# Node numbers by one-hot products in place of lookup tables in memory, in a four-layer graph network

## Chip, cores and metric

One core of one Trainium2 chip. The metric is the device time of one execution in microseconds (us). The kernel is one program; the engines named here are PE (TensorE), DVE (VectorE), ACT (ScalarE), GpSimd (POOL in the rows) and SP, which issues direct transfers.

## What is computed

50000 nodes with 128 features, 25000 edges `src`, `dst`, the edges sorted by `dst`. Four blocks follow each other; each normalizes the rows, runs a graph network on them and adds the result to `x`.

```python
edge_index = jnp.stack([src, dst])
h = jnp.maximum(_layernorm(x, axis=-1), 0.0)
x = x + L0(h, edge_index, W, b)             # 3 rounds: relu(A_norm (h W) + b)
h = jnp.maximum(_layernorm(x, axis=-1), 0.0)
x = x + L1(h, edge_attr_128, src, dst, ...) # 3 hops of attention, softmax over the edges of a receiver
h = jnp.maximum(_layernorm(x, axis=-1), 0.0)
x = x + L2(h, edge_index, edge_type_4, edge_weight, ...)  # 2 rounds, 4 relations
h = jnp.maximum(_layernorm(x, axis=-1), 0.0)
x = x + L3(h, edge_index, ...)              # 5 rounds of h + sum of neighbours, 2 products, batch norm
```

In the first block each row is scaled by `dis = rsqrt(1 + in-degree)`.

## The kernel before

The edges, padded to 25088 = 49 windows of 512, are the frame of all passes. A node that receives edges is stored at the slot of its last edge, so that a running sum over the edges of a window gives the sum of a receiver at the slot of its row. The other slots below 25088 (a receiver's earlier edges, and the padding) are holes, filled with nodes that receive nothing; the rest of these nodes lie from 25088 on. So each node gets a new number, and the rows of `x` are moved once at the start and back at the end. `perm` holds the new number of each node, `src` the new number of each edge's sender. Every pass gathers with `src` and runs windows in pairs: window w of the edges, and window w of the plain nodes.

The start of the program, which the change touches, runs in blocks with a barrier between them:

- `constants`: identity, triangle, ones; fills the table `TAB` in memory (75008 pairs) with -1.
- `edge_lists`: loads the lists as 49 lines of 512, marks where a receiver goes on (`keep`, `next_l`), counts edges per receiver by a scan, and turns lines into columns of 128 by transposes. 196 columns of 128 edges (`TILES`).
- `place_receivers`: 196 indirect transfers on GpSimd, each writing 128 pairs (slot, in-degree) to `TAB` at the receiver's number (L431). The slots of holes are noted behind position N of the same table.
- `renumber`: loads the table on 125 partitions, numbers the nodes without edges by a scan, and writes three lists to memory.
- `fill_holes`: 196 indirect lookups in `TAB` (L536) find the hole of each plain node; DVE puts them together, SP stores `PERM` and loads `perm` and the in-degrees; then 196 indirect lookups in `PERM` (L541) give `src`.
- `permute_input`: 98 windows of 512 rows of `x`. SP loads one (ring of 6), DVE measures and ACT applies the layernorm (x and h side by side, 1 KB per row), and GpSimd scatters each window by four indirect transfers to `XH` (L683): 392 in all.

Then the three `gcn_pass` calls, whose gathers are L693, and the later passes. The layernorm is spread over helpers. `ln_measure` takes for a pair of windows eight `bn_stats` (L582) and six operations on 128x8 (L588 to L596; L593 is the only tensor_scalar among them), `ln_factors` four more (L610 to L615), ACT a square root and eight activations (L623).

Each engine works through its own program in order; semaphores tie them together. `link` makes an operation on DVE wait for the one before it. Most blocks have no planner: what is written first runs first.

Of the kernel before, what the change touches and what calls it, by code (L numbers as in the profile page):

```python
# [27 lines left out]
HP, HC = 125, N // 125  # L28
LOOK = N + ES - (ES - E)
TABLE = 75008  # L30
TILE_COUNT = 68
HALF = (EW + 1) // 2
assert EW == PW == 49 and PLAIN_TAIL * J + (PW - 1) * WIN == N - ES and HP * HC == N and LOOK <= TABLE
# [60 lines left out]
def build(nc, a, out):  # L94
# [3 lines left out]
    with ctx:  # L98
# [10 lines left out]
        m.TAB = dram("TAB", [TABLE, 2])  # L109
        m.IDP = dram("IDP", [N])  # L110
        m.FIX = dram("FIX", [N], I32)
        m.PERM = dram("PERM", [N, 1], I32)
# [35 lines left out]
        place_receivers(nc, m)  # L148
        renumber(nc, m)
        fill_holes(nc, m)  # L150
        permute_input(nc, m)
# [25 lines left out]
def constants(nc, m):  # L177
    empty = m.pool[:, 0:TABLE * 2 // P]
    with semaphores(nc, "const", "z made neg tab fill") as s, nc.Block() as block:
# [14 lines left out]
        def _(v):  # L194
            nc.vector.memset(empty, -1.0).then_inc(s["fill"], 1)
# [13 lines left out]
        @block.sync  # L209
        def _(sp):  # L210
            sp.wait_ge(s["fill"], 1)
            sp.dma_start(m.TAB.rearrange("(p c) t -> p (c t)", p=P), empty).then_inc(s["tab"], 16)
            sp.wait_ge(s["tab"], 16)
# [52 lines left out]
def edge_lists(nc, m):  # L266
# [10 lines left out]
    place_i = m.pool[:, 25 * WIN:25 * WIN + TILES].bitcast(I32)  # L277
    pair = m.pool[:, 26 * WIN:27 * WIN].rearrange("p (c t) -> p c t", t=2)[:, 0:TILES, :]
    src_old = m.pool[:, 27 * WIN:27 * WIN + TILES].bitcast(I32)
    m.place_i, m.pair, m.src_old = place_i, pair, src_old  # L280
# [4 lines left out]
    with semaphores(nc, "prep", "fill ld kp d pe kept st io tws iota a vp pv dg") as s, nc.Block() as block:  # L285
        @block.sync
        def _(sp):
# [16 lines left out]
            sp.dma_start(m.keep[:], bc(m.KP.rearrange("(o c) -> o c", o=1), [P, KEEP])).then_inc(s["kp"], 16)  # L304
            sp.wait_ge(s["dg"], 1)
# [9 lines left out]
            sp.wait_ge(s["tws"], 6 * 16)  # L315

        @block.gpsimd
        def _(pool):
            nc.gpsimd.iota(pair[:, :, 0:1], pattern=[[P, TILES], [1, 1]], base=0, channel_multiplier=1,
                           allow_small_or_imprecise_dtypes=True).then_inc(s["iota"], 1)  # L320

        @block.vector
        def _(v):
# [22 lines left out]
            link(nc.vector.tensor_scalar(valid, dst, 0.0, None, ALU.is_ge))  # L346
            link(nc.vector.tensor_tensor(hole, m.next_l[0:EW, :], valid, ALU.mult))
# [8 lines left out]
            link(nc.vector.tensor_scalar(place, inc, base[0:EW, 0:1], float(N), ALU.add, ALU.add))  # L356
            link(nc.vector.tensor_tensor(place, place, hole, ALU.subtract))
            link(nc.vector.tensor_tensor(place, place, dst, ALU.subtract))
            link(nc.vector.tensor_tensor(place, place, m.next_l[0:EW, :], ALU.mult))
            link(nc.vector.tensor_tensor(place, place, dst, ALU.add))  # L360
            link(nc.vector.scalar_tensor_tensor(out=place, in0=place, scalar=-SKIP, in1=valid, op0=ALU.add, op1=ALU.mult))
            link(nc.vector.tensor_scalar(place, place, SKIP, None, ALU.add))
# [26 lines left out]
            columns(place_i.rearrange("p (w j) -> p j w", j=J), m.ps[0])  # L389
            link(nc.vector.tensor_scalar(m.ends[:].rearrange("p (w j) -> p j w", j=J), m.ps[6][:, 0:TILES].rearrange("p (j w) -> p j w", j=J),  # L390
                                         -1.0, 1.0, ALU.mult, ALU.add))
            columns(src_old.rearrange("p (w j) -> p j w", j=J), m.ps[3])
            v.wait_ge(s["iota"], 1)
            link(nc.vector.tensor_copy(pair[:, :, 1:2].rearrange("p (w j) t -> p j (w t)", j=J),
# [14 lines left out]
        def _(pe):  # L409
# [8 lines left out]
            for bank, x in ((m.ps[0], place), (m.ps[3], srcf), (m.ps[4], length), (m.ps[6], m.next_l)):  # L418
# [5 lines left out]
def place_receivers(nc, m):  # L424


# [1441 lines left out]
```

## Time and profile before

| what | us |
|---|---|
| median of 3 runs (7215.59 to 7216.06) | 7215.9 |
| profiled execution, device time | 7228.7 |
| its span | 7227.0 |
| PE busy | 4134.5 |
| DVE busy | 4411.4 |
| ACT busy | 2944.0 |
| GpSimd busy | 3827.3 |
| mean granted clock of PE | 0.909 |

The busy times are spread over stages with different limits, so their sums say little: a stage is read by who waits for whom in it. For GpSimd a row of an indirect transfer is the time in which the engine writes the transfer's descriptors; the data lands later.

### The profile page before, as it was taken

How to read it: one execution, taken by the hardware profiler on the slowest of the kernel's cores; microseconds unless marked ns; L12 is line 12 of the kernel's file. 1: busy time of each engine (PE TensorE's matmuls, PEld its weight loads, DVE VectorE, ACT ScalarE, POOL GpSimd, SP SyncE). 2: the span in 40 equal slices, each digit the busy share in tenths (PEclk: the TensorE clock that was granted, in tenths of full speed). 3: DMA queues.
4: the chain of work that ended last, by engine and by line, in shares of the span. 5: the costliest groups of instructions: out<-in, count | busy, mean ns of one | idle time of the engine just before them, and what ended most of it. 6: DMA issues, size and time to landing. Idle time of an engine off the chain costs nothing. (4 is left out here: it accounts for less than half of the span.)

```text
span 7227.0 us, 74322 instructions
## 1 busy us (share of the span) xinstructions
PE 4134.5 (57%) x19965; PEld 2596.0 (36%) x20061; DVE 4411.4 (61%) x8574; ACT 2944.0 (41%) x5898; POOL 3827.3 (53%) x3932
## 2 busy tenths in 40 slices
PE   0000000188766978889479899768686776878000
PEld 0000000176654434344247666444444443444000
DVE  2000022277799576676965589788787777878443
ACT  0000033244444434344543245437676676867000
POOL 5677677676643735536035444470716436171677
PEclk9999999999988999999689999998999999999555
DMA  1000044497798535455555477667666675767444
GB/s 48 10 1 2 27 148 149 152 314 248 244 291 268 159 103 149 109 145 134 152 164 151 152 232 246 204 205 238 206 226 210 200 234 184 252 207 226 150 153 147
DMA packets 1094584, 1236.35 MB, mean 171 GB/s; under 512 B 167725, under 2 KB 700109, under 8 KB 1094048
## 3 DMA queue, kind: packets, MB, share of 16 engines
q1 hardware_dynamic: 805110, 782.02, 33.7%
q0 software_dynamic: 141120, 282.98, 15.0%
q10 hardware_dynamic: 147946, 166.58, 6.5%
q8 instruction: 174, 2.85, 0.2%
q14 instruction: 234, 1.92, 0.1%
HBM read 729.67 MB, written 501.42 MB: 170 GB/s over the span
## 5 line engine op out<-in xcount | busy, mean ns | idle before, releaser
L693 POOL DMA_INDIRECT pool<-HA,src x1568 | 1519.1, 969 | 1681.2 <-POOLq L57 1082.9
L90 PE MATMUL ps<-ident,pool 128*128 128x128 f32 (+1 forms) x5684 | 894.1, 286 | 1649.6 <-DMA pool<-XH 1080.8
L90 PEld LDWEIGHTS ps<-ident,pool 128*128 128x128 f32 (+1 forms) x5684 | 683.8, 146 | 2191.1 <-issue 1885.5
L700 DVE TENSOR_TENSOR_SCAN ps<-keep,ps 128x512 f32<-128x512 bf16 x392 | 506.3, 1292 | 526.2 <-ACT ps L1601 271.4
L582 DVE BATCH_NORM_STATS2 wide<-pool 128x6 f32<-128x128 f32 x1372 | 284.6, 279 | 621.1 <-DMA pool<-in_x_dram 619.0
L693 POOL DMA_INDIRECT pool<-HB,src x392 | 406.7, 1038 | 470.9 <-PE ps L1338 176.6
L623 ACT ACTIVATE pool<-pool,wide 128x128 f32<-128x128 f32 x1372 | 548.8, 480 | 237.5 <-DVE wide L615 230.0
L693 POOL DMA_INDIRECT pool<-HC,src_c x392 | 381.4, 973 | 418.7 <-POOLq L57 299.9
L1773 PE MATMUL ps<-pool,w_sb 128*128 128x512 f32 x980 | 516.9, 611 | 66.6 <-DMA w_sb<-in_L_gnn_W_dram 48.7
L1818 POOL DMA_INDIRECT pool<-XZ,perm x392 | 385.2, 983 | 299.5 <-PEq L1806 180.3
L683 POOL DMA_INDIRECT XH<-pool,perm x392 | 380.1, 970 | 160.1 <-issue 106.0
L1309 PE MATMUL ps<-pool 128*128 128x512 f32 x784 | 403.3, 597 | 36.4 <-DVE pool L700 31.4
L1389 DVE TENSOR_TENSOR pool<-pool,ps 128x512 f32<-128x512 f32 x392 | 266.3, 680 | 256.8 <-DMA XH<-pool,perm 173.2
L1757 ACT ACTIVATE pool<-pool,shift,scale 128x512 f32<-128x512 f32 x490 | 394.5, 805 | 47.4 <-DMA pool<-Z 37.2
L602 ACT ACTIVATE wide<-wide 128x8 f32<-128x8 f32 (+1 forms) x196 | 39.2, 200 | 858.3 <-DVE wide L596 852.0
L1790 DVE BATCH_NORM_STATS2 stats<-pool 128x6 f32<-128x512 f32 x490 | 339.3, 693 | 73.3 <-ACT pool L1763 64.6
L1780 PEld LDWEIGHTS ps<-ident,pool 128*128 128x128 f32 x1960 | 244.3, 141 | 253.1 <-issue 138.1
L1601 ACT ACTIVATE ps<-ps,shift,scale 128x512 f32<-128x512 f32 x392 | 287.3, 758 | 109.9 <-PE ps L90 87.7
L1796 DVE COPY pool<-ps 128x512 f32<-128x512 f32 x490 | 329.4, 674 | 0.0
L1568 PE MATMUL ps<-pool,w_sb 128*128 128x512 f32 (+1 forms) x490 | 291.9, 681 | 25.9 <-ACT pool L1616 25.7
L1763 ACT ACTIVATE pool<-ps 128x512 f32<-128x512 f32 x490 | 290.5, 593 | 9.5 <-PE ps L1773 6.9
L1780 PE MATMUL ps<-ident,pool 128*128 128x128 f32 x1960 | 292.5, 273 | 0.0
(262 smaller groups left out, 9752.4 us busy)
## 6 DMA issues: line engine op xcount, KB each, us to landing
pool<-HA SPq DMA_DIRECT2D x728, 256.0 KB, 2.7
HA<-pool SPq DMA_DIRECT2D x388, 256.0 KB, 2.6
HA<-pool ACTq DMA_DIRECT2D x340, 256.0 KB, 2.9
Z<-pool SPq DMA_DIRECT2D x240, 256.0 KB
pool<-Z SPq DMA_DIRECT2D x240, 256.0 KB
pool<-XH SPq DMA_DIRECT2D x194, 256.0 KB, 5.1
HB<-pool ACTq DMA_DIRECT2D x194, 256.0 KB, 3.3
pool<-HB SPq DMA_DIRECT2D x194, 256.0 KB, 4.5
```

The lines of the kernel that those rows point to most:

```text
L90: t = nc.tensor.transpose(out[:, j * p:(j + 1) * p], tile[:p, j * P:(j + 1) * P], ident[:p, :p])
L623: r = nc.scalar.activation(y[:p, j, :], x[:p, j, :], ACT.Relu, bias=m.lnnb[q % 2][:p, c:c + 1], scale=m.lnrs[q % 2][:p, c:c + 1])
L683: pool.indirect_dma_start(out=m.XH, out_offset=bass.IndirectOffsetOnAxis(ap=m.perm[:p, w * J + j:w * J + j + 1], axis=0), in_=xh[u][:p, j, ...
L693: pool.indirect_dma_start(out=out[:, j, :], out_offset=None, in_=table, in_offset=bass.IndirectOffsetOnAxis(ap=cols[:, w * J + j:w * J + j ...
L700: return nc.vector.tensor_tensor_scan(out, m.keep[:, w * WIN:(w + 1) * WIN], x, 0.0 if before is None else before[:, WIN - 1:WIN], ALU.mul ...
L1309: nc.tensor.matmul(bM[w % 2][:], w4[r], mr[r], start=(r == 0), stop=(r == J - 1), skip_group_check=True).then_inc(s["mm"], 1)
L1757: nc.scalar.activation(act_t[i % 3][:, 0:c], x[:, 0:c], ACT.Relu, bias=m.shift[:], scale=m.scale[:]).then_inc(s["a"], 1)
L1773: nc.tensor.matmul(bS[i % 4][:, 0:c], m.w_sb[:], act_t[i % 3][:, 0:c], start=True, stop=True).then_inc(s["pz"], 1)
L1780: x = nc.tensor.transpose(bY[k % 4][:p, j * P:(j + 1) * P], yT[k % 4][:, j * p:(j + 1) * p], m.ident[:])
L1790: nc.vector.bn_stats(m.stats[:, w * 6:w * 6 + 6], yT[i % 4][:, 0:c]).then_inc(s["bs"], 1)
L1796: nc.vector.tensor_copy(ho[k % RO][:p], bY[k % 4][:p]).then_inc(s["hv"], 1)
L1818: pool.indirect_dma_start(out=xz[u][:p, j, :], out_offset=None, in_=m.XZ, in_offset=bass.IndirectOffsetOnAxis(ap=m.perm[:p, w * J + j:w * ...
```

## The change

`place_receivers`, `renumber`, `fill_holes` and `permute_input` go, with the table `TAB`, and one block, `arrange`, takes their place. A node from 25088 on now keeps its number, unless it receives edges: then its row is at the slot of its last edge, and its own number becomes a hole. A hole below 25088 that is no end of a receiver is one as before. The k-th node below 25088 that receives nothing goes to the k-th hole.

Numbers are split in two parts, `high * 128 + low` (`split`, by adding and taking away a large constant). A table of 392 x 128 numbers then is a matrix, and a set of writes to it is a sum of products of two one-hot matrices, 128 edges at a time. A lookup is a product that picks a row by the high part, and a sum over the row times a one-hot of the low part. `arrange` has four loops over the 49 windows in DVE's program:

- `count` (loop A): two comparisons per column of 128 edges, 128 and 392 wide, bf16; PE adds up a product in one bank.
- `vacant` (loop B): three per column, 128, 196 and 196 wide, the latter two with two pointer scalars.
- `choose` and `picked` (loop C), two groups of 98 rows: per window two comparisons of 512 columns on 98 partitions, 8 products on PE, and four multiply-and-sum operations of 256 columns from PSUM with an accumulator output.
- the same with four groups (loop D): four comparisons, 16 products, four sums; its result is `src`.

The rows of `x` are read in another way. GpSimd gathers `x[dst]` for each edge slot (196 transfers), so that receivers come by their slots without a new number, and SP loads the rows from 25088 on. Both are normalized in pairs and stored by SP. After loop C the rows below 25088 are loaded, normalized, and scattered by 196 transfers to their holes (receivers are out of bounds and skipped). A layernorm step (`ln_step`) stands after every third window in loops A to C and after every second in D. The three loops hold 16 steps each; after C comes one more, one stands between C and D, and D has 25. A step's factors are made in the step after it. A last block loads `perm`.

```diff
@@ constants @@
-            nc.vector.memset(empty, -1.0).then_inc(s["fill"], 1)
...
-            sp.dma_start(m.TAB.rearrange("(p c) t -> p (c t)", p=P), empty).then_inc(s["tab"], 16)
@@ edge_lists @@
-            nc.gpsimd.iota(pair[:, :, 0:1], pattern=[[P, TILES], [1, 1]], base=0, channel_multiplier=1,
+            nc.gpsimd.iota(count_e, pattern=[[1, WIN]], base=0, channel_multiplier=WIN,
...
-            link(nc.vector.tensor_scalar(place, inc, base[0:EW, 0:1], float(N), ALU.add, ALU.add))
+            link(nc.vector.tensor_scalar(place, inc, base[0:EW, 0:1], 1000.0, ALU.add, ALU.add))
             link(nc.vector.tensor_tensor(place, place, hole, ALU.subtract))
...
+            link(nc.vector.tensor_tensor(place, place, hole, ALU.mult))
+            link(nc.vector.tensor_scalar(place, place, -1000.0, None, ALU.add))
+            v.wait_ge(s["iota"], 1)
+            link(nc.vector.tensor_tensor(count_e, count_e, dst, ALU.subtract))
+            link(nc.vector.tensor_tensor(count_e, count_e, m.next_l[0:EW, :], ALU.mult))
+            link(nc.vector.tensor_tensor(count_e, count_e, dst, ALU.add))
+            split(v, nc, link, srcf, P, shi, None, t2, TILES)
+            nc.vector.tensor_copy(shi16, shi).then_inc(s["hi"], 1)
...
+            for x, bank in ((c_dst, m.ps[0]), (c_src, m.ps[3]), (c_len, m.ps[4]), (c_ke, m.ps[7]), (c_val, m.ps[1])):
+                columns(x.rearrange("p (w j) -> p j w", j=J), bank)
@@ place_receivers, renumber, fill_holes, permute_input: removed @@
@@ new @@
+def split(v, nc, link, x, radix, high, low, tmp, centre):
+    link(nc.vector.tensor_scalar(tmp, x, 1.0 / radix, (1 - radix) / (2.0 * radix), ALU.mult, ALU.add))
+    link(nc.vector.tensor_scalar(tmp, tmp, ROUND, None, ALU.add))
+    link(nc.vector.tensor_scalar(high, tmp, -ROUND, None, ALU.add))
+    if low is not None:
+        link(nc.vector.scalar_tensor_tensor(out=low, in0=high, scalar=-float(radix), in1=x, op0=ALU.mult, op1=ALU.add))
+    if centre:
+        link(nc.vector.tensor_scalar(high, high, -float(centre), None, ALU.add))
+
+def arrange(nc, m):
+    RE, RZ, RH = 5, 7, 7
+    GROUP, GROUPS = 98, 4
...
+        @block.sync
+        def _(sp):
+            def load(z):
+                u = z % RZ
+                after(sp, fz[u], 16 * len(range(u, min(z, PW), RZ)))
+                after(sp, sc[u], 16 * J * len([y for y in range(u, z, RZ) if y >= PW]))
+                if z < PW:
+                    p = parts(EW + z)
+                    sp.dma_start(zb[u][:p, :, 0:P], quads(m.a["x"], ES + z * WIN, p)).then_inc(lz[u], 16)
+                else:
+                    sp.dma_start(zb[u][:, :, 0:P], lanes(m.a["x"], (z - PW) * WIN)).then_inc(lz[u], 16)
+            def store(q):
+                p = parts(EW + q)
+                sp.wait_ge(s["no"], q + 1)
+                sp.dma_start(lanes(m.XH, q * WIN), xe[q % RE]).then_inc(se[q % RE], 16)
+                sp.dma_start(quads(m.XH, ES + q * WIN, p), zb[q % RZ][:p]).then_inc(fz[q % RZ], 16)
+            for z in range(5):
+                load(z)
+            for q in range(EW):
+                if q == 15:
+                    sp.wait_ge(s["kq"], 1)
+                    sp.dma_start(m.KHI.rearrange("(h c l) -> c h l", h=2, l=P), krow.rearrange("c (h l) -> c h l", h=2)).then_inc(s["kd"], 16)
+                    sp.wait_ge(s["kd"], 16)
+                    sp.dma_start(line, bc(m.KHI.rearrange("(o c) -> o c", o=1), [GROUP, ES])).then_inc(s["kb"], 16)
+                store(q)
+                load(q + 5)
+            sp.wait_ge(s["ot"], EW)
+            sp.dma_start(line, bc(m.SHI.rearrange("(o c) -> o c", o=1), [GROUP, ES])).then_inc(s["sb"], 16)
+            for z in range(EW + 5, PW + EW):
+                load(z)
...
+        @block.gpsimd
+        def _(pool):
...
+            for w in range(EW):
+                u = w % RE
+                after(pool, se[u], w // RE * 16)
+                for j in range(J):
+                    c = w * J + j
+                    pool.indirect_dma_start(
+                        out=xe[u][:, j, 0:P], out_offset=None, in_=m.a["x"],
+                        in_offset=bass.IndirectOffsetOnAxis(ap=idx_d[:, c:c + 1], axis=0)).then_inc(ge[u], 16)
...
+            pool.wait_ge(s["sx"], 1)
+            for v in range(EW):
+                z = PW + v
+                pool.wait_ge(s["no"], EW + v // 2 + 1)
+                for j in range(J):
+                    c = v * J + j
+                    pool.indirect_dma_start(
+                        out=m.XH, out_offset=bass.IndirectOffsetOnAxis(ap=idx_s[:, c:c + 1], axis=0),
+                        in_=zb[z % RZ][:, j, :], in_offset=None, bounds_check=N - 1, oob_is_err=False).then_inc(sc[z % RZ], 16)
...
+        @block.tensor
...
+            def look(w, first, table, groups):
+                for h in range(2):
+                    k = 2 * (first + w) + h
+                    pe.wait_ge(s["ot"], first + w + 1)
+                    after(pe, s["sl"], k - 3)
+                    for jj in range(2):
+                        for g in range(groups):
+                            x = nc.tensor.matmul(m.ps[k % 4][:, jj * 256:(jj + 1) * 256], sel[(first + w) % 2][g][:, (2 * h + jj) * P:(2 * h + jj + 1) * P],
+                                                 table[:, g, :], start=(g == 0), stop=(g == groups - 1), skip_group_check=True)
+                    x.then_inc(s["pl"], 1)
...
+        @block.vector
...
+            def count(w):
+                for c in range(w * J, (w + 1) * J):
+                    after(v, s["hm"], c - RH + 1)
+                    nc.vector.tensor_scalar(lo1[c % RH], m.iota2[:, 0:P], dlo[:, c:c + 1], None, ALU.is_equal)
+                    nc.vector.tensor_scalar(hi1[c % RH], m.iotac, res1[:, c:c + 1], None, ALU.is_equal).then_inc(s["oh"], 1)
+
+            def vacant(w):
+                for c in range(w * J, (w + 1) * J):
+                    if c < RH:
+                        v.wait_ge(s["hm"], TILES)
+                    after(v, s["fm"], c - RH + 1)
+                    nc.vector.tensor_scalar(lo1[c % RH], m.iota2[:, 0:P], elo[:, c:c + 1], None, ALU.is_equal)
+                    nc.vector.tensor_scalar(hi1[c % RH][:, 0:TILES], m.iotac[:, 0:TILES], c_ke[:, c:c + 1], vhi[:, c:c + 1], ALU.is_equal, ALU.mult)
+                    nc.vector.tensor_scalar(hi1[c % RH][:, TILES:2 * TILES], m.iotac[:, 0:TILES], c_ke[:, c:c + 1], c_val[:, c:c + 1],
+                                            ALU.is_equal, ALU.mult).then_inc(s["fo"], 1)
+
+            def choose(w, first, groups):
+                if w == 0:
+                    v.wait_ge(s["sb"] if first else s["kb"], 16)
+                after(v, s["pl"], 2 * (first + w - 1))
+                for g in range(groups):
+                    x = nc.vector.tensor_scalar(sel[(first + w) % 2][g], line[:, w * WIN:(w + 1) * WIN], m.iotap[0:GROUP, g:g + 1], None, ALU.is_equal)
+                x.then_inc(s["ot"], 1)
+
+            def picked(w, first, low, res):
+                for h in range(2):
+                    k = 2 * (first + w) + h
+                    v.wait_ge(s["pl"], k + 1)
+                    after(v, s["sl"], k - 1)
+                    for jj in range(2):
+                        c = w * J + 2 * h + jj
+                        y = nc.vector.scalar_tensor_tensor(out=junk[2 * h + jj], in0=m.iota2, scalar=low[:, c:c + 1], in1=m.ps[k % 4][:, jj * 256:(jj + 1) * 256],
+                                                           op0=ALU.is_equal, op1=ALU.mult, accum_out=res[:, c:c + 1])
+                    y.then_inc(s["sl"], 1)
+
+            q = 0
+            for w in range(EW):
+                count(w)
+                if w % 3 == 2:
+                    ln_step(q)
+                    q += 1
...
+            choose(0, EW, GROUPS)
+            for w in range(EW):
+                if w + 1 < EW:
+                    choose(w + 1, EW, GROUPS)
+                picked(w, EW, slo, res2)
+                if w % 2 == 0 and q <= BATCHES:
+                    ln_step(q)
+                    q += 1
```

## Rows read from the trace of the kernel before

**Rows 1.** The page's 40 slices: GpSimd's busy tenths, 181 us each.
```profile
POOL 5677677676643735536035444470716436171677
```
**Rows 2.** Busy time by stage: PE, PEld, DVE, ACT, POOL, then PE's clock, DMA share, GB/s.
```profile
61.60:326.30 264.70, 0.00 (x0) 0.00 (x0) 0.00 (x0) 0.00 (x0) 191.80 (x196) 1.00 0.02 1
352.30:606.60 254.30, 0.00 (x0) 0.00 (x0) 3.69 (x4) 0.53 (x1) 186.43 (x196) 1.00 0.10 3
866.00:1409.90 543.90, 0.00 (x0) 0.00 (x0) 142.55 (x833) 165.90 (x441) 380.08 (x393) 1.00 0.40 142
```
**Rows 3.** Groups by line, 0 to 1500 us: busy us, mean ns, idle before and releasers.
```profile
L683 POOL DMA_INDIRECT XH<-pool,perm x392 | 380.1, 970 | 160.1 <-issue 106.0 <-ACT pool L623 53.4 <-DMA XH<-pool,perm 0.6
L431 POOL DMA_INDIRECT TAB<-pool x196 | 191.8, 979 | 117.7 <-issue 63.2 <-PEq L427 54.5
```
**Rows 4.** Timeline in `permute_input`: start us, duration us, instruction.
```profile
872.30 0.17 DVE L596 SCALAR_TENSOR_TENSOR wide<-wide 128x8 f32<-128x8 f32 x1
872.46 1.64 DVE L582 BATCH_NORM_STATS2 wide<-pool 128x6 f32<-128x128 f32 x8
...
874.13 0.17 DVE L588 TENSOR_TENSOR wide<-wide 128x8 f32<-128x8 f32 x1
874.22 0.17 DVE L589 TENSOR_TENSOR wide<-wide 128x8 f32<-128x8 f32 x1
...
875.60 1.64 DVE L582 BATCH_NORM_STATS2 wide<-pool 128x6 f32<-128x128 f32 x8
```
**Rows 5.** Timeline near 1500 us, and the same line's group over the trace.
```profile
1499.77 1.10 DVE L820 SCALAR_TENSOR_TENSOR pool<-ps,dis,bias_row 128x128 f32<-128x128 f32 x4
...
L820 DVE SCALAR_TENSOR_TENSOR pool<-ps,dis,bias_row 128x128 f32<-128x128 f32 x588 | 162.0, 338 | 6.3 <-PE ps L790 6.3
```
**Rows 6.** Groups by form in `edge_lists`, 15 to 62 us; L377 has two pointers.
```profile
L377 DVE TENSOR_SCALAR pool<-pool,small 49x512 f32<-49x512 f32 x1 | 0.5, 536 | 0.0
...
L362 DVE TENSOR_SCALAR pool<-pool 49x512 f32<-49x512 f32 x1 | 0.4, 418 | 0.0
...
L398 DVE TENSOR_SCALAR pool<-pool 128x196 f32<-128x196 f32 x1 | 0.3, 262 | 0.0
```
**Rows 7.** Line L593 over the whole trace: ns, minimum, median, maximum.
```profile
L593 DVE TENSOR_SCALAR wide<-wide x196: 157/165/415, 872.1 to 4618.9; 128x8 f32<-128x8 f32 x147, 128x4 f32<-128x4 f32 x49
```
**Rows 8.** Groups by line, 0 to 1500 us, on DVE.
```profile
L593 DVE TENSOR_SCALAR wide<-wide 128x8 f32<-128x8 f32 x49 | 10.4, 212 | 0.0
```
**Rows 9.** Timelines of GpSimd and DVE from 940 to 952 us.
```profile
947.83 0.97 POOL L683 DMA_INDIRECT XH<-pool,perm  x1 [0.30 <-issue]
...
948.41 0.37 DVE L593 TENSOR_SCALAR wide<-wide 128x8 f32<-128x8 f32 x1
```
**Rows 10.** Timeline in `fill_holes`, 357 to 368 us.
```profile
350.93 7.18 SPq L522 DMA_DIRECT2D pool<-TAB  x1
...
359.90 0.95 POOL L536 DMA_INDIRECT pool<-TAB,pool  x1 [0.30 <-issue]
360.27 0.36 DVE L564 TENSOR_SCALAR pool<-pool 128x392 f32<-128x392 f32 x1 [9.78 <-DMA pool<-TAB]
...
361.16 0.95 POOL L536 DMA_INDIRECT pool<-TAB,pool  x1 [0.30 <-issue]
```
**Rows 11.** GB/s in 40 slices of 1.05 us, 20 to 62 us.
```profile
GB/s 0 0 0 0 18 30 767 0 431 335 671 96 719 48 719 48 719 48 719 48 774 0 82 14 0 21 23 41 10 0 0 0 0 66 133 113 125 125 23 0
```
**Rows 12.** Timeline at the start of the first GCN pass.
```profile
1397.25 0.92 POOL L683 DMA_INDIRECT XH<-pool,perm  x1 [0.30 <-issue]
...
1409.88 1.00 POOL L693 DMA_INDIRECT pool<-XH,src  x1 [11.71 <-POOLq L57]
```
**Rows 13.** Timeline of PE in the relation pass, near 4000 us.
```profile
4000.60 0.60 PE L90 MATMUL ps<-ident,pool 128*128 128x128 f32 x4
4000.60 0.36 PEld L90 LDWEIGHTS ps<-ident,pool 128*128 128x128 f32 x3 [0.29 <-issue]
...
4000.93 0.10 PEld L1301 LDWEIGHTS ps<-pool,pick 128*128 128x128 bf16 x1
4001.03 0.38 PE L1301 MATMUL ps<-pool,pick 128*128 128x512 bf16 x1
```

More of the change, by code:

```diff
@@ L421, in _ @@
             last.then_inc(s["pe"], 1)
-def place_receivers(nc, m):
-    with semaphores(nc, "place", "sc") as s, nc.Block() as block:
-        @block.gpsimd
-        def _(pool):
-            for c in range(TILES):
-                pool.indirect_dma_start(
-                    out=m.TAB, out_offset=bass.IndirectOffsetOnAxis(ap=m.place_i[:, c:c + 1], axis=0),
-                    in_=m.pair[:, c, :], in_offset=None, bounds_check=TABLE - 1, oob_is_err=False).then_inc(s["sc"], 16)
-            pool.wait_ge(s["sc"], TILES * 16)
@@ new lines, in _ @@
+        @block.scalar
+        def _(act):
+            act.wait_ge(s["dz"], 1)
+            nc.scalar.activation(c_len, c_len, ACT.Sqrt).then_inc(s["st"], 1)
+            for q in range(BATCHES + 1):
+                if q < BATCHES:
+                    ln_root(nc, act, m, s, q, J * len(batch(q)))
+                if q >= 1:
+                    act.wait_ge(s["nb"], q)
+                    for i, (x, p) in enumerate(batch(q - 1)):
+                        r = ln_apply(nc, m, q - 1, i, x[:, :, 0:P], x[:, :, P:2 * P], p)
+                    r.then_inc(s["no"], 1)
@@ L677, in _ @@
-        @block.gpsimd
-        def _(pool):
-            for w in range(NW):
-                u, p = w % ring, part(w)
-                pool.wait_ge(s["no"], w // 2 + 1)
-                for j in range(J):
-                    pool.indirect_dma_start(
-                        out=m.XH, out_offset=bass.IndirectOffsetOnAxis(ap=m.perm[:p, w * J + j:w * J + j + 1], axis=0),
-                        in_=xh[u][:p, j, :], in_offset=None).then_inc(sc[u], 16)
-            for u in range(ring):
-                pool.wait_ge(sc[u], len(range(u, NW, ring)) * 16 * J)
+            n = [0]
@@ new lines, in _ @@
+            link(nc.vector.tensor_tensor(run_, run_, tot, ALU.subtract))
+            link(nc.vector.tensor_tensor(run_, run_, m.ps[2][:, 0:2 * TILES], ALU.add))
+            link(nc.vector.scalar_tensor_tensor(out=idn, in0=run_, scalar=-1.0, in1=cnt, op0=ALU.add, op1=ALU.add))
+            for w in range(EW):
+                vacant(w)
+                if w % 3 == 2:
+                    ln_step(q)
+                    q += 1
+            v.wait_ge(s["fm"], TILES)
+            nc.vector.tensor_copy(run_, m.ps[1][:, 0:2 * TILES]).then_inc(s["tq"], 1)
@@ new lines, in _ @@
+            v.wait_ge(s["ft"], 1)
+            link(nc.vector.tensor_copy(ftab, m.ps[7][0:GROUP, :].rearrange("h (g c) -> h g c", g=2)))
+            choose(0, 0, 2)
+            for w in range(EW):
+                if w + 1 < EW:
+                    choose(w + 1, 0, 2)
+                picked(w, 0, klo, res1)
+                if w % 3 == 2:
+                    ln_step(q)
+                    q += 1
+            while q < EW:
+                ln_step(q)
+                q += 1
+            v.wait_ge(s["sl"], 2 * EW)
@@ new lines, in _ @@
+            link(nc.vector.scalar_tensor_tensor(out=tmp, in0=has[:, 0:TILES], scalar=SKIP, in1=res1, op0=ALU.mult, op1=ALU.add))
+            nc.vector.tensor_copy(idx_s, tmp).then_inc(s["sx"], 1)
+            ln_step(q)
+            q += 1
+            link(nc.vector.tensor_scalar(m.iotan, m.iotan, float(ES), None, ALU.add))
+            for x, home in ((slice(0, TILES), res1), (slice(TILES, 2 * TILES), m.iotan)):
+                link(nc.vector.tensor_tensor(idn[:, x], idn[:, x], home, ALU.subtract))
+                link(nc.vector.tensor_tensor(idn[:, x], idn[:, x], has[:, x], ALU.mult))
+                link(nc.vector.tensor_tensor(idn[:, x], idn[:, x], home, ALU.add))
```

356 lines of the change are left out of this document (173 added, 183 removed).

## The prediction

> **What bounds the kernel now.** I read the 40 slices of the page first: GpSimd is busy from the first of them on, 5 to 7 tenths in the first twelve [rows 1]. I then cut the start into stages and read PE and DVE beside it [rows 2]. From 61.6 to 1409.9 us, 1348.3 us, GpSimd issues indirect transfers one after the other while PE does nothing: 196 that place receivers, 196 lookups in TAB, 196 lookups in PERM (that stage is like the one before it), 392 scatters of normalized rows. Some 26 us of renumbering on 125 partitions lie between the first two. A transfer takes 0.95 to 0.98 us with about 0.3 us before the next (`issue`) [rows 3], so one starts every 1.26 to 1.28 us, whether it moves 8 bytes or 1 KB per partition. In the scatter stage DVE is busy 143 of 544 us [rows 2]. So this part is bound by the number of indirect transfers, and after it come 5817 us that the edit doesn't touch in code.
>
> The profiled execution took 7228.7 us, span 7227.0, against a median of 7215.9. I make the sum against 7228.7 and subtract 12.8 at the end.
>
> **The change, part by part.** *Removed*: everything between 61.6 and 1409.9. *Added*: `arrange`, then a short block that loads `perm`. In `arrange` DVE's program order is the schedule: four loops of 49 windows, with 75 layernorm steps strewn in by hand (16, 16, 16 and one more, then 26). GpSimd has 196 gathers and 196 scatters, PE small products.
>
> *Spacing of DVE instructions.* Independent 128x8 operations start 0.09 us apart though one lasts 0.17; eight `bn_stats` of 128 last 1.64 together, 0.2 each [rows 4]; four STT of 128 columns with a PSUM input and a pointer scalar take 1.10 together and 0.34 alone, so 0.254 apart [rows 5]. So spacing is duration less 0.084. A tensor_scalar lasts 0.262 at 196 columns and 0.418 at 512: 0.165 plus 0.5 ns per column; two pointers add 0.118, so 0.06 each [rows 6]. That is f32. The new ones are bf16 in and out, of which the trace has none. Above, they cost f32's 0.5 ns per column; below, nothing per column. I take the middle, 0.26, since both sides are half as wide, with 0.15 fixed. The Trainium skill (VectorE: DVE Perf Modes, The perf-mode tier table) gives tensor_scalar four elements a cycle for bf16 and two for f32 in SBUF. The trace agrees for f32 (0.5 ns); by the page the bf16 terms would be those I take, by f32's row the sum is 70 us longer.
>
> *Loop A, `count`* (196 columns of edges): 128 columns 0.16 and 392 columns 0.23, 0.40 together, 78 us. *Loop B, `vacant`*: 0.16 and two of 196 columns with two pointers, 0.25 each, 0.66, 129 us. *Loop C, `choose` and `picked` with two groups*: two of 512 columns at 0.264; four STT of 256 columns, 0.254 and 128 more columns at 1.04 ns, 0.387 each, and an accumulator output that the trace doesn't show: between nothing and a whole small instruction (0.17). I take 0.165, since its result has to be out first. 2.74 per window, 134 us. *Loop D, four groups*: 3.27 per window, 160 us.
>
> *Layernorm steps*: start to start 3.14 us each [rows 4]; in A to C 49 steps, 153 us; D 26, 82 us. The steps in A to C wait for the gathers. Four gathers are 5.04 us, and a step comes every 8 to 13 us, so they are hidden; without that cover 196 x 1.26 is 247 us. ACT's work, 166 us in the old stage of 544 [rows 2], stays hidden.
>
> *Waits*: L582 behind three semaphore waits starts 0.16 after L596, where an operation without a wait starts 0.09 after its forerunner [rows 4]. 500 instructions in A to C that wait for PE, at half of 0.08: 20 us.
>
> *GpSimd and DVE in each other's way.* L593 is the tensor_scalar of the layernorm step, the only form of that kind beside GpSimd's transfers. Its median is 0.165, but it reaches 0.415 [rows 7], its mean in the scatter stage is 0.212 [rows 8], and the one shown, in the last part of a transfer, takes 0.37 and ends with it [rows 9]. The tensor_scalar of 392 columns at 360.27, early in a transfer, takes its 0.36, and the next transfer starts 1.26 after the last [rows 10]. So a transfer holds up such an operation for at most 0.25 us. 1078 of them in A to C at 0.047 on average (0.212 less 0.165), times 0.7 since GpSimd has less to do there: 35 us. In D the reverse matters: 196 transfers, each late by some 0.05: 10 us. Bounds: nothing, and 0.25 for each of 392 transfers, 98 us.
>
> *Loop D is bound by the scatters*, if narrowly: DVE needs 160 + 78 = 238 us, the scatters took 380 us busy and 140 of idle time after the first one for 49 batches in the old stage [rows 3], 10.6 per batch, so 24.5 batches take 261. Before the first of them come 13 us of small operations on DVE between C and D, then one window, one step and ACT, 10 us. With the landing D is 286 us.
>
> *SP's queue.* Store, load and the two broadcasts of 4.9 MB share it. The 6.3 MB of `keep` was moved in 16 of these slices of 1.05 us, 17 us [rows 11]; 4.9 MB take 13. In B the ring hides it: gather 20 needs store 15, five steps later. Before D it is issued some 3 us ahead of the end of C, and the small operations cover it; without them it costs 13. Loads of phase D wait for scatters seven windows back, and the loop (scatter, landing, load, measure, factors, ACT) is about 18 us for two batches of 21: hidden, with 3 us to spare. GpSimd's scatters stand behind `sx`, set at the end of C, and nothing else is queued there.
>
> *The rest*: `edge_lists` grows by 5 small operations on 49x512 at 0.5 to 0.7 and two column copies, 4 us net; setup of `arrange` 8; between A and B some 30 linked operations, 13; B to C 2.5. The last scatter started 12.6 us before the first gather of the GCN pass [rows 12]; now two such changes of stage and a strided load like that of TAB at 350.93, which was in 9.3 us later [rows 10]: 23 us.
>
> *Sum*: 66 + 8 + A (78+50) + 13 + B (129+50) + 2.5 + C (134+53) + D 286 + 23 + waits 20 + contention 45 = 958 us, against 1409.9. Saved: 452 us. 7228.7 less 452 is 6776.9; less 12.8, 6764 us.
>
> PE is no bound in this sum: loop D gives it 16 bf16 products of 256 columns per window; weights and a product of 512 columns took 0.10 + 0.38 one behind the other, and four of 128 f32 columns are done in 0.60, 0.15 each, with three loads of weights beside them [rows 13]. With bf16 and 256 columns I take 0.17; 16 x 0.17 is 2.7, under DVE's 3.3. Later passes have the same instructions and counts, so I give them nothing.
>
> **Rivals.** *PE sets the lookups.* With one window of lookahead and products that don't overlap their weights, 16 x 0.48 = 7.7 us a window in D, 377 us in place of 261, and 3.8 in place of 2.7 in C, 54 more: 170 us, so 6934. For it: two PSUM banks' worth of waits between PE and DVE. Against: the 0.15 spacing.
>
> *GpSimd waits whenever DVE runs tensor_scalar.* Then transfers proceed only beside bn_stats, STT and idle time. In A to C a batch would need 5 us of these and has 3, so each step waits 2 us more, 98 us; in D a batch needs 10.6 free us and DVE's tensor_scalars add 2.1: 53 us. With that 6764 + 151 - 45 = 6870. For it: L593's 0.37. Against: the transfer at 359.90 lost nothing.
>
> *Slower: descriptors starve.* If a transfer beside DVE's tensor_scalar took t instead of 1.27, A to C have room for 2.85 each (some 560 / 196), D for 1.33. The saving is gone at 196 (t - 2.85) + 196 (t - 1.33) = 452, t = 3.24 us; at 3.3 it would be 7238. Nothing in the rows comes near it. The Trainium skill (SBUF — State Buffer, A bandwidth-pool intuition that's wrong) tells of a GpSimd DMA of 620 ns that took about 3100 beside a DVE copy, as it couldn't write descriptors. By that rule, an estimate, with 0.3 between, transfers would start 3.4 apart and the sum be 7277. The trace shows a hold of 0.25 us in the other direction, and none in this one.
>
> *The change doesn't cut transfers* can't be: 588 are gone from the program.
>
> **How the numbers follow.** Forecast 0.68, with its own range 6690 to 6840 (bf16 at f32's rate and all small terms up; no contention and no waits down). GpSimd held up 0.14 (6870). PE as bound 0.11 (up to 6934). Slower 0.02. Something quicker than all this 0.05. For 8 in 10: 6695 to 6890. Faster 0.97, same 0.01, slower 0.02; 0.2% is about what a measurement of this kernel tells from no change.
>
> **What would show it.** The first gather of the GCN pass near 958 us. Four stretches on DVE of about 135, 185, 195 and 265 us. tensor_scalar of 392 columns near 0.32 us and of 512 near 0.35; 0.42 would mean f32's rate. GpSimd dense only in D, one transfer per 1.3 us. Wrong if transfers last over 1.5 us, if DVE waits for PE in the lookups, or if the later passes move.

## The result and the profile after

The changed kernel takes 6676.8 us (median of 4 runs, 6667.7 to 6681.0) against 7216.0 for the kernel before beside it: ratio 0.925, 95% interval 0.9234 to 0.9266, 539 us saved. The direction and most of the amount were as forecast (452 us, 6764), but the time is 87 us under the forecast and 18 under the lower end of the stated range, 6695. The profiled execution took 6678.3 us, span 6676.6.

I read the end of the rebuilt part first. The GCN pass's first gather, at 1409.88 us before [rows 12], is now at 865.29, where the sum said 958. So 544.6 of the 550 us between the two profiled executions are in this part, and the miss is 93 us of its length. The later passes add 6 us to the miss, and 11 us come off it again because the forecast took 12.8 us off for the step from profiled execution to median: the changed kernel's profiled execution is only 1.5 us above its median. The last scatter and that first gather, from GpSimd's timeline:

```profile
842.25 0.97 POOL L586 DMA_INDIRECT XH<-pool,perm  x1 [0.30 <-issue]
865.29 0.99 POOL L828 DMA_INDIRECT pool<-XH,src  x1 [22.06 <-POOLq L55]
```

Then the busy time by stage of the changed kernel (columns as in [rows 2], whose stages of the kernel before these replace): start, A, gap, B, gap, C, from C's end to the first scatter, the scatters, the tail.

```profile
61.60:68.40 6.80, 0.00 (x0) 0.00 (x0) 6.23 (x16) 0.37 (x1) 5.26 (x8) 1.00 0.73 222
68.40:198.10 129.70, 80.80 (x195) 20.24 (x195) 127.00 (x662) 49.73 (x133) 69.49 (x71) 0.61 0.56 178
198.10:212.30 14.20, 5.46 (x12) 2.85 (x11) 11.30 (x31) 1.40 (x4) 4.88 (x6) 0.62 0.61 173
212.30:387.80 175.50, 99.44 (x196) 20.40 (x196) 172.18 (x860) 54.15 (x144) 56.70 (x60) 0.50 0.49 159
387.80:390.40 2.60, 1.17 (x5) 0.66 (x4) 1.26 (x3) 0.15 (x1) 0.00 (x0) 0.50 0.63 228
390.40:547.40 157.00, 90.59 (x392) 50.12 (x392) 153.30 (x780) 54.52 (x145) 52.91 (x56) 0.51 0.47 154
547.40:592.70 45.30, 11.74 (x59) 8.63 (x60) 21.61 (x90) 9.86 (x26) 0.00 (x0) 0.58 0.64 200
592.70:843.20 250.50, 133.79 (x739) 94.18 (x737) 191.96 (x924) 79.73 (x211) 191.03 (x196) 0.65 0.33 108
843.20:865.30 22.10, 0.00 (x0) 0.00 (x0) 0.00 (x0) 0.00 (x0) 0.04 (x2) 0.50 0.33 13
```

DVE is busy 98% of A, B and C (third figure after the length), 77% of the scatter stretch, and only half of the 45 us before it. A, B and C last 129.7, 175.5 and 157.0 us; without the two terms that stood apart (waits 20, contention 45) the sum gave them 128, 179 and 187. Whatever waits and contention cost is inside these lengths already. The balance of the 93 us: waits 20 and contention 45 that don't appear, C 30 shorter, start 6 and B 3.5 shorter; against that A and the gap behind it 3 longer, and from C's end to the gather 318 us in place of 286 + 23, 9 longer.

DVE's groups from the start to 900 us show the sizes (busy us, mean ns, idle before and its releasers):

```profile
L423 DVE BATCH_NORM_STATS2 wide<-pool 128x6 f32<-128x128 f32 (+1 forms) x588 | 120.5, 277 | 33.5 <-issue 33.5
L713 DVE TENSOR_SCALAR pool<-pool,wide 98x512 bf16<-98x512 bf16 x294 | 91.5, 366 | 19.4 <-DMA pool<-SHI 19.3
L723 DVE SCALAR_TENSOR_TENSOR pool<-bias_row,pool,ps 128x256 bf16<-128x256 bf16 x196 | 85.9, 474 | 3.8 <-PE ps L636 2.8
L723 DVE SCALAR_TENSOR_TENSOR rowsc<-bias_row,pool,ps 128x256 bf16<-128x256 bf16 x196 | 85.5, 472 | 1.9 <-PE ps L636 1.9
L696 DVE TENSOR_SCALAR pool<-wide,pool 128x392 bf16<-128x392 bf16 x196 | 67.0, 342 | 0.0
L723 DVE DVE_READ_ACCUMULATOR pool<-bias_row,pool,ps 128x1 f32 x196 | 15.8, 80 | 0.0
```

PE makes the lookups wait 5 us in all (2.8 and 1.9 at L723). One wait of 19.3 us stands on a single selector: for the broadcast of SHI. And the accumulator output that I had priced blind is an instruction of its own, 80 ns. The timelines show how these instructions follow each other, first in loop A:

```profile
69.14 0.31 DVE L696 TENSOR_SCALAR pool<-wide,pool 128x392 bf16<-128x392 bf16 x1
69.38 0.24 DVE L695 TENSOR_SCALAR pool<-bias_row,pool 128x128 bf16<-128x128 bf16 x1
69.54 0.31 DVE L696 TENSOR_SCALAR pool<-wide,pool 128x392 bf16<-128x392 bf16 x1
69.77 0.24 DVE L695 TENSOR_SCALAR pool<-bias_row,pool 128x128 bf16<-128x128 bf16 x1
69.93 0.42 DVE L696 TENSOR_SCALAR pool<-wide,pool 128x392 bf16<-128x392 bf16 x1
...
192.26 0.31 DVE L696 TENSOR_SCALAR pool<-wide,pool 128x392 bf16<-128x392 bf16 x1
192.49 0.25 DVE L695 TENSOR_SCALAR pool<-bias_row,pool 128x128 bf16<-128x128 bf16 x1
192.65 0.32 DVE L696 TENSOR_SCALAR pool<-wide,pool 128x392 bf16<-128x392 bf16 x1
```

One column of edges takes 0.40 us (69.14 to 69.54), which is the two durations less 0.084 each, as forecast. These are among the first seven columns, where the program has no wait for PE yet. At 192 us each L695 stands behind a semaphore wait for PE, long satisfied, and a column takes 0.39: the wait adds nothing. The operation at 69.93, 0.42, is one that met GpSimd. Then in loop C:

```profile
534.41 0.48 DVE L723 SCALAR_TENSOR_TENSOR rowsc<-bias_row,pool,ps 128x256 bf16<-128x256 bf16 x1
534.81 0.08 DVE L723 DVE_READ_ACCUMULATOR rowsc<-bias_row,pool,ps 128x1 f32 x1
534.81 0.47 DVE L723 SCALAR_TENSOR_TENSOR pool<-bias_row,pool,ps 128x256 bf16<-128x256 bf16 x1
535.21 0.08 DVE L723 DVE_READ_ACCUMULATOR pool<-bias_row,pool,ps 128x1 f32 x1
```

The read of the accumulator starts at the same moment as the next product-and-sum, and these start 0.40 apart, 0.387 being the price without any accumulator. Last, the change from C to D:

```profile
555.66 1.61 SPq L555 DMA_DIRECT2D pool<-SHI  x1
...
580.12 2.19 DVE L713 TENSOR_SCALAR pool<-pool,wide 98x512 bf16<-98x512 bf16 x8 [19.34 <-DMA pool<-SHI]
...
592.71 1.01 POOL L586 DMA_INDIRECT XH<-pool,perm  x1 [66.80 <-ACT pool L464]
```

SyncE issues the broadcast at 555.66, behind the stores of rows that ScalarE finished last, and 24 us pass until DVE's selectors run. From 592.71 on GpSimd issues a scatter every 1.28 us (249.5 us for 195 spacings).

### The profile page after: what moved, and what is told of

It is laid out like the page before. It is cut to its first block and busy times, and to the rows that moved or that the text cites. A ratio compares the mean times of both kernels' runs of the same rounds, so it can differ in the third digit from the quotient of the medians.

```text
span 6676.6 us, 80314 instructions
## 1 busy us (share of the span) xinstructions
PE 4561.3 (68%) x21659; PEld 2796.4 (42%) x21659; DVE 4942.5 (74%) x11084; ACT 3028.1 (45%) x6119; POOL 3254.6 (49%) x3345
## 5 line engine op out<-in xcount | busy, mean ns | idle before, releaser
L464 ACT ACTIVATE pool<-pool,wide 128x128 f32<-128x128 f32 x1568 | 627.1, 480 | 243.2 <-DVE wide L456 228.9
L423 DVE BATCH_NORM_STATS2 wide<-pool 128x6 f32<-128x128 f32 x1568 | 324.4, 278 | 35.2 <-issue 33.5
L841 DVE SCALAR_TENSOR_TENSOR ps<-keep,ps 128x512 f32<-128x512 bf16 x147 | 102.4, 696 | 305.3 <-PE ps L1097 305.3
L573 POOL DMA_INDIRECT pool<-in_x_dram,perm x196 | 188.3, 961 | 275.0 <-DMA XH<-pool 228.5
```

The lines of the kernel that those rows point to most:

```text
L423: ins = nc.vector.bn_stats(st[:p, c:c + 6], x[:p, j, :])
L464: r = nc.scalar.activation(y[:p, j, :], x[:p, j, :], ACT.Relu, bias=m.lnnb[q % 2][:p, c:c + 1], scale=m.lnrs[q % 2][:p, c:c + 1])
```

## The experiments

My theory was that the 93 us are sizes, not another mechanism: DVE's order bounds A to C, where accumulators and semaphore waits are free and GpSimd costs little, the scatters bound D, and the broadcast is the one term that was too small. Its rivals: contention does cost tens of us and something else was overpriced; the lookups bind D after all; PE is near its limit. Figures for "first scatter" and "first gather" (GCN pass) are of each run's profile; in the changed kernel they are 592.7 and 865.3. A ratio is that of a kernel's median to the median of the kernel before, run beside it on the same chip (7216 to 7223 us).

**Accumulator outputs left out.**

```diff
-   op0=ALU.is_equal, op1=ALU.mult, accum_out=res[:, c:c + 1])
+   op0=ALU.is_equal, op1=ALU.mult)
...
```

> The accumulator outputs of the 392 scalar_tensor_tensors of both lookups are left out (196 in C, 196 in D); the scatters' places are then the numbers 0 to 25087 in order, the edges' nodes the old numbers. If an accumulator output costs its reader's own time behind each product (the prediction's 0.165 us), C gets 32 us shorter, 157 to 125. My theory: the operation that reads the accumulator lies beside the next product, and C gets 0 to 5 us shorter; D keeps its length, as scatters bound it.

Measured: 6681.1 us median, first scatter at 590.0, first gather at 862.9. Two product-and-sums without the output, in C:

```profile
535.94 0.86 DVE L723 SCALAR_TENSOR_TENSOR rowsc<-bias_row,pool,ps 128x256 bf16<-128x256 bf16 x2
536.72 0.86 DVE L723 SCALAR_TENSOR_TENSOR pool<-bias_row,pool,ps 128x256 bf16<-128x256 bf16 x2
```

A pair takes 0.78 where a pair with outputs took 0.81, and the end of C is 2.1 us earlier, with a copy of 0.26 put in ahead of it. So C's 196 outputs cost about 2 us, not 32. The whole time is not shorter (ratio 0.9248): behind the first gather the profiled execution takes 8 us more than the changed kernel's. The edges of the later passes are others in this run; that they are the cause is not tested.

**No indirect gathers in A to C.**

```diff
-   for j in range(J):
...
-       pool.indirect_dma_start(out=xe[u][:, j, 0:P], in_=m.a["x"], in_offset=...)
+   sp.dma_start(xe[w % RE][:, :, 0:P], lanes(m.a["x"], w * WIN)).then_inc(ge[w % RE], 16)
...
```

> The receivers' rows are not gathered: 49 plain loads of 512 rows each on SyncE's queue, of the same bytes, take the place of GpSimd's 196 gathers in loops A to C, so the rows normalized there are the wrong ones. My theory (GpSimd's transfers hardly hold up DVE): A, B and C together get 5 to 20 us shorter. The prediction's term (35 us in A to C): they get 30 to 40 shorter, and the tensor_scalars of 392 and 196 columns fall to a mean equal to their median.

Measured: 6669.6 us (ratio 0.9233), first scatter at 582.2, first gather at 855.3. DVE's group of 392 columns in this run:

```profile
L695 DVE TENSOR_SCALAR pool<-wide,pool 128x392 bf16<-128x392 bf16 x196 | 61.4, 313 | 0.0
```

The operation of 392 columns falls from a mean of 342 ns to 313, and D begins 10.5 us earlier: 6.2 us of it from A, 1.9 from B, 1.7 from C. That is the whole cost of 196 transfers to DVE in A to C, 0.05 us each. The prediction's 35 us is out.

**The second lookup left out.** The selectors, products and sums of D and the broadcast of SHI go; the layernorm steps and the scatters stay.

```diff
...
-   choose(0, EW, GROUPS)
    for w in range(EW):
-       if w + 1 < EW:
-           choose(w + 1, EW, GROUPS)
-       picked(w, EW, slo, res2)
        if w % 2 == 0 and q <= BATCHES:
```

> The second lookup is left out: no selectors, products or picked sums in loop D and no broadcast of SHI; m.src gets the old numbers, so the edges of later passes are others. If the scatters bound D (my theory), the 196 scatters still take 245 to 255 us from first to last; what goes is the wait for the broadcast and the first two windows of DVE before the first scatter, 20 to 37 us in all. If DVE's lookups bound D or hold up the scatters, the scatter stretch itself shrinks as well, to the 235 us that 1.2 us each would give or less, and more than 45 us go.

Measured: 6648.3 us (ratio 0.9215). First and last scatter and first gather:

```profile
567.82 1.01 POOL L584 DMA_INDIRECT XH<-pool,perm  x1 [41.71 <-ACT pool L464]
...
817.09 0.97 POOL L584 DMA_INDIRECT XH<-pool,perm  x1 [0.30 <-issue]
840.10 1.00 POOL L820 DMA_INDIRECT pool<-XH,src  x1 [22.04 <-POOLq L55]
```

The scatters take 249.3 us with the lookup gone and 249.5 with it: in D the lookup lies wholly beside them. All it costs is 25 us at the start of D, and 19 of these are the wait for the broadcast.

**The scatters replaced by plain stores.**

```diff
-   for j in range(J):
-       pool.indirect_dma_start(out=m.XH, ..., in_=zb[z % RZ][:, j, :]).then_inc(sc[z % RZ], 16)
+   sp.dma_start(lanes(m.XH, v * WIN), zb[(PW + v) % RZ]).then_inc(sc[(PW + v) % RZ], 16)
...
```

> The 196 indirect scatters of D are replaced by 49 plain stores of 512 rows on SyncE's queue, which overwrite rows 0 to 25087 in order. It shows how far DVE is below the scatters in D. My theory: D's loop falls from 250 us to the 8.3 us that DVE needs for two windows and a step, times 24.5, so 200 to 210 us: 40 to 50 us off the whole. Rival (the lookups bind too, with PE and DVE in each other's way): 235 or more. If loads and stores on one queue bind: no gain.

Measured: 6610.1 us (ratio 0.9152), first gather at 800.4, 65 us earlier. DVE runs D from 580.4 to 781 us, 200 us, and its wait for loads (33.5 us at L423 in the changed kernel, where loads wait for buffers that the scatters free) is gone. So DVE needs 200 us of D and the scatters 250; they bind by 50, and "if narrowly" in the prediction was too careful. The gain is over the 40 to 50 us expected, because the scatters also start 12.6 us behind DVE's first selectors of D, and this goes too; the last 3 us are a shorter tail.

**Every product of D done twice.**

```diff
-   for g in range(groups):
+   for g in list(range(groups)) * (2 if first else 1):
```

> Same results. Every product of loop D is done twice over, so TensorE has 32 of 256 columns per window in place of 16; C is as before. In the changed kernel it is busy 3.4 us a window, DVE 4.15 and GpSimd 5.1. My theory (PE no bound, in third place): doubled it needs 6.8 a window and becomes the bound, D is 49 x 6.8 = 333 plus 10, 75 to 95 us more. If PE were already what holds D up (the rival), D would double nearly, over 200 us more. If most of its busy time is waiting for operands: less than 40.

Measured: 6676.1 us (ratio 0.925), the changed kernel's own time. This expectation failed: I had expected 75 to 95 us. PE's group from 592 to 843 us (busy us, mean ns, idle before), first in the changed kernel:

```profile
L636 PE MATMUL ps<-alpha,pool 98*128 98x256 bf16 x742 | 134.7, 367 | 95.7 <-DVE pool L713 95.7
```

and then with twice the products, with the busy time of the scatter stretch (the changed kernel's is shown above, with PE's clock at 0.65):

```profile
592.70:843.20 250.50, 185.45 (x1504) 153.85 (x1504) 195.24 (x940) 82.31 (x218) 188.15 (x194) 0.89 0.33 107
```

```profile
L636 PE MATMUL ps<-alpha,pool 98*128 98x256 bf16 x1504 | 185.5, 289 | 48.2 <-DVE pool L713 48.2
```

These are 742 of D's 784 and 1504 of its 1568 products; the others ran before this stretch. Twice the products take 38% more time, not 100%: the mean granted clock rises from 0.65 to 0.89, and a product's mean falls from 367 ns to 289. My estimate of 6.8 us a window failed in both its steps. PE is busy 142.7 us for D's 784 products, 2.9 us a window and not 3.4, and I doubled it at the low clock. Doubled so, 2.9 would still have made D some 35 us longer; with the higher clock the 1568 products take 195.5 us, 4.0 a window. The result is also under the 40 us that I had named for a PE that mostly waits for operands. The run doesn't take the two apart, but the clock fits most of it: busy time per product went from 0.182 to 0.125 us, a factor of 1.46, where the mean clock rose by 1.37. The first scatter is 3.5 us later (596.2); DVE's waits for PE go from some 2 us to 21, which its 50 us of slack take up.

**The start of D: the layernorm step earlier.** The step whose factors let the first scatters go is put ahead of the wait for the broadcast.

```diff
+   ln_step(q)
+   q += 1
    choose(0, EW, GROUPS)
```

> Same results. The layernorm step whose factors belong to rows 49 is put ahead of DVE's wait for the broadcast of SHI. My theory: the first two windows of scatters start at about 568 instead of 592.7 us and run under the wait; but the next step still stands behind the broadcast (580 us) and a window of lookups, near 590, so only the 8 scatters of that step are won, 8 x 1.28 = 10 us. Rival (DVE sets the pace of D): nothing is won, 6677. Rival (whole wait covered): 20 to 24 us.

Measured: 6662.2 us (ratio 0.9236), first gather at 852.4, 12.9 us earlier.

```profile
567.18 1.01 POOL L586 DMA_INDIRECT XH<-pool,perm  x1 [41.72 <-ACT pool L464]
...
577.74 2.19 DVE L713 TENSOR_SCALAR pool<-pool,wide 98x512 bf16<-98x512 bf16 x8 [14.69 <-DMA pool<-SHI]
...
590.18 0.97 POOL L586 DMA_INDIRECT XH<-pool,perm  x1 [13.03 <-ACT pool L464]
```

Eight scatters run under the wait, then GpSimd stands 13 us for the next step, which is behind the broadcast.

**The broadcast earlier, in one piece**, from ScalarE's queue as soon as C's last selectors have read the old row.

```diff
-   sp.wait_ge(s["ot"], EW)
-   sp.dma_start(line, bc(m.SHI...)).then_inc(s["sb"], 16)
...
+   if q == EW - 2:
+       act.wait_ge(s["ot"], EW)
+       act.dma_start(line, bc(m.SHI...)).then_inc(s["sb"], 16)
```

> Same results. The broadcast of SHI is issued from ScalarE's queue when the last selectors of loop C are made (about 538 us) and no longer behind SyncE's stores and loads (555.7 us). My theory: it lands near 562, DVE's wait of 19.3 us is gone, the first scatter starts 18 to 20 us earlier, and the whole time falls by as much, to about 6658. Rival (the transfer itself is slowed by the stores of loop C to the same landing): no change.

Measured: 6674.7 us (ratio 0.9247), first gather 858.3, 7.0 earlier. The expectation missed:

```profile
537.36 0.59 ACTq L597 DMA_DIRECT2D pool<-SHI  x1
...
549.64 7.77 SPq L541 DMA_DIRECT2D XH<-pool  x1
...
560.56 1.65 DVE L423 BATCH_NORM_STATS2 wide<-pool 128x6 f32<-128x128 f32 x8 [13.59 <-DMA pool<-in_x_dram]
```

Issued 18 us earlier, the broadcast makes a store take 7.8 us to issue in place of 0.36, and DVE waits 13.6 us for a load of rows. So the broadcast of 4.9 MB in one piece, sent beside stores and loads, made these late instead of the selectors: moving it moved the wait. With both edits:

> Same results, with both of the two edits before. If they overlap (both remove the same wait): the early broadcast gives 18 to 20, and the early step lets scatters start near 567 and fills the 10 us of the first window: 27 to 31 us in all, about 6647. If D's rate of scatters is set by anything else than their own 1.28 us, less than 20.

Measured: 6662.5 us (ratio 0.9235), first scatter at 580.9, first gather at 853.7. The 27 to 31 us expected did not come. It is no better than the moved step alone: DVE now waits 13.2 us for rows at L423.

**The broadcast in seven pieces**, each issued during C when the selectors of its seven windows are made:

```diff
+   def piece(k):
+       cols = slice(7 * k * WIN, 7 * (k + 1) * WIN)
+       sp.wait_ge(s["ot"], 7 * (k + 1))
+       sp.dma_start(line[:, cols], bc(m.SHI[cols]...)).then_inc(s[f"sb{k}"], 16)
...
        load(q + 5)
+       if q >= 33 and q % 2 == 1 and q < 47:
+           piece((q - 33) // 2)
...
```

> Same results. Only the broadcast of SHI in seven pieces during loop C, the order of the layernorm steps as in the changed kernel. My theory: DVE's wait of 19.3 us at D's first selectors is gone and no load waits in its place; first scatter at 573 to 575 and first gather of the GCN pass at 845 to 848, 18 to 20 us earlier. Rival (as with the whole broadcast issued early, the wait only moves to loads and stores): at most 7 us earlier.

Measured: 6655.1 us (6654.0 to 6658.5, ratio 0.9223), first scatter at 573.9, first gather at 846.7. The 18.6 us are there and nothing waits in their place. Then the pieces together with two layernorm steps that come earlier: one ahead of D's small operations, one behind them and ahead of D's first selectors.

> Same results. The broadcast of SHI is cut into seven pieces of seven windows, each issued during loop C as soon as the old contents of its windows have been read, and the two layernorm steps before D's first scatters stand ahead of the small operations. My theory (a 4.9 MB broadcast holds other transfers up for some 20 us wherever it is issued in one piece, and D is a fixed 250 us from its first scatter on): no wait for it anywhere, first scatter at 558 to 565, first gather of the GCN pass 28 to 35 us earlier than in the changed kernel, about 6645 us. Rival (the pieces slow the gathers and loads of loop C by as much as they save): 6660 to 6677.

Measured: 6651.3 us (ratio 0.9209, 0.9194 to 0.9225), first scatter 562.4, first gather 837.4. It was run again in five rounds beside the changed kernel on one chip:

> The changed kernel once more, unchanged, beside the version with pieces and moved steps: 6672 to 6682 us, first gather of the GCN pass at 865.

> The version with the broadcast in seven pieces and the two layernorm steps moved, once more, on one chip with the changed kernel: 20 to 30 us under it, since its first gather of the GCN pass came 28 us earlier and no later pass is touched.

Measured: 6673.2 us for the changed kernel (6667.6 to 6681.0, first gather at 865.5), 6651.8 for this one (6643.4 to 6655.4): 21 us, 0.3%, less. GpSimd's timeline of it:

```profile
562.07 1.11 POOL L591 DMA_INDIRECT XH<-pool,perm  x1 [36.82 <-ACT pool L464]
...
814.46 0.98 POOL L591 DMA_INDIRECT XH<-pool,perm  x1 [0.30 <-issue]
837.52 1.00 POOL L838 DMA_INDIRECT pool<-XH,src  x1 [22.08 <-POOLq L55]
```

The scatters take 252.4 us, 2.9 more than before, 2 of them in one gap behind the eighth scatter; all else is the earlier start. It beats both kernels. Of the 28 us at the first gather 21 reach the end; the pieces alone keep 18 of 18.6, so that the moved steps add 3 us to the whole, which the spread of the runs does not tell from nothing. Where the other few us go in the later passes I did not find.

## Why the prediction was right and where it failed

*Right.* What bounded the kernel before was the number of indirect transfers, and the saving came from cutting them. The bf16 tensor_scalar: 392 columns have a median of 0.312 us, 128 columns 0.243, so 0.26 ns a column; f32's 0.5 is out. 0.26 was the value taken, the middle between two bounds. The Trainium skill (VectorE: DVE Perf Modes, The perf-mode tier table) gives tensor_scalar twice the rate in bf16 that it has in f32, and the trace agrees: 0.26 against 0.5 ns. Spacing as duration less 0.084, the gathers hidden in A to C (GpSimd waits for the ring 228 us), D bound by scatters, the tail of 23 us held too.

*Luck.* A, B and D came out within 2, 3.5 and 9 us, but in part because errors cancelled. Without the gathers, and so without contention, A, B and C last some 124, 174 and 155 us, 2 of these for the accumulators; the terms with no contention, waits or accumulators are 128, 179 and 155. Most of these 12 us are the layernorm step: 2.93 us from start to start (193.27 to 196.20 in A) and not 3.14, 49 times. In D the stretch before the first scatter took 22 us more than the 23 of the sum, while the scatters took 249.5 and not 261: a batch of eight is 8 x 1.28 = 10.2, not 10.6.

*Failed: the term "GpSimd and DVE in each other's way", 45 us.* It measured 10.5 in A to C where I had 35, and the 10 us in D did not come: the scatters take 249.5 us beside the lookups and 249.3 without them. The step that failed was to take the mean excess of one small operation in the old scatter stage, where GpSimd makes one transfer after the other [rows 8], and spread it over 1078 operations at 0.7. In the old stage 15 of the 49 L593 are over 25 ns longer than the median, by 0.155 us in the mean. In A to C it is 112 of some 1130 tensor_scalars, by 0.13 us: a late one costs about the same, but one in ten is late, where the term took 0.7 times one in three. GpSimd has an indirect transfer under way only 39% of the time there (179 of 462 us in the three stages), not 70%, and there are five and a half of those operations for each transfer, of which the trace shows mostly none or one late. By the lower share of time alone the term would still be 28 us. So I read the price as one per transfer, 0.05 us, and not per DVE operation; no run varies the two apart.

*Failed: the accumulator output at 0.165 us each*, 32 us in C. I had its bounds, nothing and 0.17, and took the upper end for a dependency that isn't there; the experiment gives 2 us in C.

*Failed: "waits", 20 us.* An operation that waits for PE, which is long done, starts like one without a wait: 0.40 us per column in A is the bare sum. In the first columns, which have no such wait, it is 0.40 too. No kernel without the waits was run.

*Failed: the broadcast before D, "the small operations cover it".* It was issued 8 us after C's end, not 3 ahead of it, because SyncE's queue first waits for ScalarE's last rows (the store before it is tied to the normalized rows, and those to DVE's steps behind C), and it took some 24 us beside stores and loads, not 13. DVE stood 19 us. This one had the other sign and hid part of the miss.

*The range.* Its lower end was built from the contention and the waits alone: 6764 less 45 less 20 is 6699. The accumulator's own lower bound, nothing, which the prediction names, was not taken in; with its 32 us in C the end would have been at 6667, and the measured 6677 inside.

*The balance.* Accumulators 30, contention 34.5, waits 20, layernorm steps and small rest of A to C 12, start 6, scatter spacing 11.5, landing 2 were too much; the start of D 22 and the gaps 1 too little. That leaves 92 of the 93 us.

*Rivals.* PE as the bound is out twice over: 5 us of waits, and twice the products change nothing. GpSimd waiting whenever DVE runs tensor_scalar is out: the changed kernel lies 193 us under that rival's 6870, and D's scatters last 0.975 us in the mean beside them, 0.970 before [rows 3]. The slower rival needed transfers of 3.24 us and is out by the same row. The Trainium skill (SBUF — State Buffer, A bandwidth-pool intuition that's wrong) has a GpSimd DMA held up fivefold beside a DVE copy. Beside these bf16 tensor_scalars of up to 0.35 us the trace does not agree: the 0.975 us stand against 0.970, and what hold there is goes the other way.

*Later passes* hardly moved (5.8 us less), as forecast. The cause of these few us is open.

## What to carry to other kernels

A small cost that is multiplied by hundreds (an accumulator read, a satisfied wait, a clash of two engines) decides the range: keep each one's zero in the lower end, and don't carry the price of a clash from a stage where the other engine works most of the time to one where it mostly rests. When a large broadcast refills a row buffer between two phases, try cutting it and sending each piece as soon as its part of the buffer has been read: here that took away a 19 us wait, while the same broadcast sent early in one piece only made other transfers late. When one engine bounds a loop by count, as the scatters did D, work on the others beside it is free up to its slack, and what stands before the loop's first step counts in full.

## What the hardware did that I had not expected

Reading the accumulator (80 ns) runs beside the next operation and costs 0.01 to 0.02 us of spacing. With TensorE idle the rows show either level of its granted clock: 1.00 in the kernel before [rows 2], 0.50 in D of the run without the second lookup (567.8 to 817 us). In the changed kernel it is 0.50 to 0.65 from loop A to the last scatter, in B at the 1.2 GHz level throughout (0.50), though PE is busy over half of A, B, C and D. Doubling its products in D lifts the mean to 0.89 and leaves the time as it was, so PE had more room in D than its busy time at the low clock suggests.
